# Last attention layer: the mixing matmul with the aggregates as stationary operand

## The chip, the cores and the metric

One Trainium2 chip, one of its cores. The metric is the device time of one execution in microseconds (us); the median over several executions counts. The engines of the core are named as in the profile: PE is TensorE, with PEld for its weight loads, DVE is VectorE, ACT is ScalarE, POOL is GpSimd, and SP is SyncE, which issues most of the DMAs. The trace is that of one profiled execution of the kernel before.

## The reference, cut to what matters

Four graph layers stand one behind the other, each with a residual and a LayerNorm. The first is a stack of five attention layers over 50000 nodes and 25000 edges, sorted by target; the change is in the fifth.

```python
def _gat_layer(x, src, dst, edge_attr_full, W, att, b, ew, eb):
    edge_emb = edge_attr_full @ ew.T + eb
    xw = x @ W
    xj = xw[src].reshape(-1, H, D) + edge_emb.reshape(-1, H, D)
    ...
    msg = xj * alpha[..., None]
    aggr = jax.ops.segment_sum(msg, dst, num_segments=N)
    return aggr.mean(axis=1) + b
...
for l in range(5):
    h = _gat_layer(h, src, dst, edge_attr_full, weights[l], atts[l], ...)
    if l < 4:
        h = jax.nn.relu(h)
```

So the fifth layer has no relu: its result is the mean over two heads of the mixed aggregates plus a bias `b` of 128 values. D is 128, H is 2, an edge has 16 features.

## The kernel before, in words

`gat_layer` (L1117) is called five times; `last` is true in the fifth call. The edges stand in 196 tiles of 128; the loop goes over 98 pairs of tiles, and seven pairs make a group, so there are 14 groups. Every engine has its own instruction list, written out in full, and the lists meet only at semaphores. A step of the loop, for pair i:

- POOL gathers the source rows of the pair into `gat_G` by two indirect DMAs (L777). It starts the layer with 17 pairs at once and then waits for the aggregation of earlier pairs.
- ACT `weigh` (L1488): four activations write `gat_Gw`, the source rows times their attention weights. At k = 5 and 6 of a group (k counts its pairs) ACT weighs two pairs in one step, at k = 3 and 4 none, else one.
- DVE `one_hot` (L1348, L1355) writes the one-hot matrix of targets and adds the nodes' own rows into `gat_Gw` in four instructions.
- PE `aggregate` (L1594, L1595): for each tile two matmuls with a half of `gat_Gw` as weights and one with the weighed edge features `gat_wex` as weights. Each float32 matmul stands in the trace as two passes, each a weight load and a matmul instruction, so `aggregate` has 12 passes of 128 columns.
- ACT `evict` copies the sums to `gat_aggT` (L1496) and `gat_aggE` (L1498).
- PE `mix` (L1606, L1607): weights `gat_wh` of each head, then `gat_ewT`, over the 256 columns of the pair, six passes. The result has features on partitions and nodes on columns, in one buffer `gat_psZ`.
- ACT `relu` (L1503) adds the bias of each feature and writes `gat_hT`. In the last layer the function is Identity.
- PE `to_rows` (L1617 in the last layer) turns the two tiles of `gat_hT`, one pass each; ACT `to_rows` (L1512) writes the rows, and SP stores them (L1242) to `gat_out`.
- DVE `pieces` (L1361, L1364) takes the first and last column of each tile's sums for the runs that cross tiles.

Once in a group DVE works out the attention weights of the next one: `source_scores` (L1268), `own_scores` and `scores` (L1280 to L1309), `weights` (L1316 to L1324) and `take_weights` (L1330). Between `weights` and `take_weights` PE turns the result (`turn_weights`, L1579); in PE's list that stands between `aggregate` of pair k = 5 and the mixing of pair k = 4, and ACT's double `weigh` of the next group's first pair stands behind the rows of that step.

In its step i PE does `aggregate(i)`, `mix(i-1)`, `to_rows(i-2)`; ACT does `evict(i)`, `relu(i-1)`, `to_rows(i-2)` and then `weigh` for a later pair. Behind the loop a tail joins the runs that cross tiles and scatters 196 corrected rows.

Of the kernel before, what the change touches and what calls it, by code (L numbers as in the profile page):

```python
# [15 lines left out]
P = 128  # L16
D = 128
# [1099 lines left out]
def gat_layer(nc, K, I, l):  # L1117

    C, H = K.cols, GAT_HEADS  # L1120
    NP, NG, PG = C // 2, C // GM, GM // 2
    E2 = H * EDGE_F
    last = l == GAT_LAYERS - 1
    table, first, w = (K.gat_out, 0, D) if last else (K.tables[l + 1], K.rows, ROWW)
    RG, RS, RO, RR, RA = 3, 6, 6, 5, 4
# [5 lines left out]
    with ExitStack() as ctx:  # L1131
# [23 lines left out]
            "seq", "fill_out", "fill_in", "ox_in", "sq", "own_turned", "own_scored", "scores_turned", "step", "to_exp", "exped", "alphas", "alphas_turned", "al",  # L1155
            "weighed", "wex", "looped", "agg", "aggT", "aggE", "mixed", "hT", "rowed", "rows_done", "pieces", "sc", "st_in",
            "weights", "weights_turned", "wc", "px", "pe", "pie_turned", "pieE_turned", "pr", "prE", "cw", "ox_weighed", "comb", "summed", "aggX", "zx",
            "hTx", "rows_x", "ox", "xsc", "scattered", "padded", "zeroed", "stored"))
        g_in = [A.sem(f"g_in{j}") for j in range(RG)]
        stats_out, kept = A.sem("stats_out"), A.sem("kept")  # L1160
        mk_in, ex_in = [A.sem(f"mk_in{j}") for j in range(2)], [A.sem(f"ex_in{j}") for j in range(2)]
# [11 lines left out]
        with nc.Block(no_gpsimd_drain=True) as block:  # L1173
# [18 lines left out]
            @block.sync  # L1192
            def _(eng):
                def load_group(g):
                    j = g % 2
                    if g >= 2:
                        eng.wait_ge(s.alphas, g - 1)
                        eng.wait_ge(s.wex, g - 1)
                    for h in range(H):
                        eng.dma_start(mk[h * GM:(h + 1) * GM, j, :, :].rearrange("p k q -> p (k q)"), K.mk_dram[g * GM:(g + 1) * GM, :]  # L1200
                                      ).then_inc(mk_in[j], 16)
                    eng.dma_start(ex[:, j, :, :], I.ex_pad[:, g * GM:(g + 1) * GM, :]).then_inc(ex_in[j], 16)

                def load_own(i):
                    if i >= RO:
                        eng.wait_ge(s.looped, i - RO + 1)
                    eng.dma_start(own[:, i % RO, :, :], rows_of(K.tables[l], K.rows, i)).then_inc(own_in[i % RO], 16)

                def store_ends():
                    eng.wait_ge(kept, NG)  # L1210
                    with nc.allow_non_contiguous_dma(reason="two columns of each tile"):
                        for h in range(H):
                            for k in range(3):
                                eng.dma_start(K.stats_dram[h, k, :, :].rearrange("(g t) e -> t g e", t=GM), ends[h * GM:(h + 1) * GM, :, k, :]
                                              ).then_inc(stats_out, 16)

                with nc.allow_non_contiguous_dma(reason="two columns of each tile"):
                    if l > 0:
                        eng.wait_ge(s.seq, 3)
                        eng.dma_start(K.fill_dram, seq4[:, :]).then_inc(s.fill_out, 16)  # L1220
                        eng.wait_ge(s.fill_out, 16)
                        for j in range(2):
                            for h in range(H):
                                eng.dma_start(fill[h * GM:(h + 1) * GM, :, j, :],
                                              K.fill_dram[2 * j + h, :].rearrange("(g t e) -> t g e", t=GM, e=2)).then_inc(s.fill_in, 16)
                    else:
                        for h, (a, b) in enumerate(half):
                            eng.dma_start(K.ox[0:b - a, h, :], K.tables[0][K.rows:K.rows + C * P, :].rearrange(
                                "(t q) w -> t q w", q=P)[a:b, 0, :]).then_inc(s.ox_in, 16)
                load_group(0)  # L1230
                for i in range(RO - 1):
                    load_own(i)
                load_group(1)
                for i in range(NP + 3):
                    g, k = divmod(i, PG)
                    if i + RO - 1 < NP:
                        load_own(i + RO - 1)
                    if i == NP - 9:
                        store_ends()
                    if i >= 3:  # L1240
                        eng.wait_ge(s.rows_done, i - 2)
                        eng.dma_start(rows_of(table, first, i - 3), rows[:, (i - 3) % RR, :, :]).then_inc(row_out[(i - 3) % RR], 16)  # L1242
                    if i < NP and k == 0 and 1 <= g < NG - 1:
                        load_group(g + 1)
                    if i == NP - 7:
                        eng.wait_ge(stats_out, 16 * 3 * H)
                        for k in range(3):
                            eng.dma_start(st[:, k, :], K.stats_dram[:, k, :, :].rearrange("h t e -> h (t e)")).then_inc(s.st_in, 16)

            @block.vector  # L1250
            def _(eng):
                step = Order(eng, s.step)
                eng.memset(wex[:, :, :, E2:P], 0.0).then_inc(s.padded, 1)
                eng.memset(prE[:, :, :, :, :], 0.0).then_inc(s.zeroed, 1)
                if l > 0:
                    eng.memset(seq4[:, :], 0.0).then_inc(s.seq, 1)
# [215 lines left out]
            def _(eng):  # L1472
# [18 lines left out]
                def evict(i):  # L1491
                    eng.wait_ge(s.agg, i + 1)
                    if i >= RA:
                        eng.wait_ge(s.px, i - RA + 1)
                        eng.wait_ge(s.pe, i - RA + 1)
                    eng.activation(aggT[:, i % RA, :, :, :].rearrange("p t h q -> p (t h q)"), psG[i % 2][:, :], ACT.Copy  # L1496
                                   ).then_inc(s.aggT, 1)
                    eng.activation(aggE[:, i % RA, :, :].rearrange("p t q -> p (t q)"), psE[i % 2][:, 0:2 * P],  # L1498
                                   ACT.Copy).then_inc(s.aggE, 1)

                def relu(i):
                    eng.wait_ge(s.mixed, i + 1)
                    eng.activation(hT[:, i % RA, :], psZ[:, 0:2 * P], ACT.Identity if last else ACT.Relu,  # L1503
                                   bias=K.gat_bias[:, l:l + 1]).then_inc(s.hT, 1)
# [24 lines left out]
                for i in range(NP + 2):  # L1529
                    g, k = divmod(i, PG)  # L1530
                    if i == NP - 3:
                        eng.wait_ge(s.to_exp, NG + 1)
                        eng.activation(p[:, 0, :], p[:, 0, :], ACT.Exp).then_inc(s.exped, 1)
                    if i < NP:
                        evict(i)
                    if 1 <= i and i - 1 < NP:
                        relu(i - 1)
                    if i == NP + 1:
                        carried(0, P)
                    if 2 <= i:  # L1540
                        to_rows(i - 2)
                    if i < NP and k == 3 + late(g) and g + 1 < NG:
                        exp(g + 1)
                    for ahead in {3: (), 4: (), 5: (2, 3), 6: (3, 4)}.get(k, (4,)):
                        if i + ahead < NP:
                            weigh(i + ahead)
# [11 lines left out]
            def _(eng):  # L1558
# [40 lines left out]
                def mix(i):  # L1599
# [5 lines left out]
                    for h in range(H):  # L1605
                        eng.matmul(o, K.gat_wh[:, l, h, :], aggT[:, i % RA, :, h, :], start=(h == 0), stop=False)  # L1606
                    eng.matmul(o, K.gat_ewT[:, l, :], aggE[:, i % RA, :, :].rearrange("p t q -> p (t q)"), start=False, stop=True  # L1607
                               ).then_inc(s.mixed, 1)

                def to_rows(i):  # L1610
                    eng.wait_ge(s.hT, i + 1)
                    if i >= 2:
                        eng.wait_ge(s.rows_done, i - 1)
                    for t in range(2):
                        o, of = psR[i % 2][:, t * w:(t + 1) * w], hT[:, i % RA, t * P:(t + 1) * P]
                        if last:
                            mm = eng.transpose(o, of, K.ident[:, :])  # L1617
                        else:
                            mm = eng.matmul(o, of, K.ident_v[:, l + 1, :], start=True, stop=True)  # L1619
                    mm.then_inc(s.rowed, 1)  # L1620

                turn_own(0).then_inc(s.own_turned, 1)
# [3 lines left out]
                for i in range(NP + 2):  # L1626
# [12 lines left out]
                                mm = eng.transpose(psT[:, (e0 * H + h) * D:(e0 * H + h + 1) * D], pie[:, h, e0, 0:P], K.ident[:, :])  # L1639
                        mm.then_inc(s.pie_turned, 1)  # L1640
                    if 1 <= i and i - 1 < NP:
                        mix(i - 1)
                    if i == NP:
                        eng.wait_ge(s.pr, 1)
                        eng.wait_ge(s.pe, P // 2)
# [5 lines left out]
                                at = 2 * E2 + (n * 3 + j) * H  # L1651
                                mm = eng.transpose(psT[0:b - a, at:at + H], of[:, 0, 2 * a + e0:2 * b:2], K.ident[0:H, 0:H])
                        mm.then_inc(s.weights_turned, 1)
                    if 2 <= i:
                        to_rows(i - 2)

                eng.wait_ge(s.px, NP)
# [29 lines left out]
                for h in range(H):  # L1687
                    mm = eng.matmul(psE[0][0:E2, P:C], prE[0:m, 1, 0, h, :], K.ident[0:m, 0:m], start=False, stop=(h == H - 1))
                mm.then_inc(s.summed, 1)
                eng.wait_ge(s.hT, NP)  # L1690
                eng.wait_ge(s.aggX, 2)
                for h in range(H):
                    eng.matmul(psZ[:, 0:C], K.gat_wh[:, l, h, :], aggX[:, h, :], start=(h == 0), stop=False)
# [1381 lines left out]
def gnn_stack(nc, I, out, rows, cols):  # L3075

    L, C = GAT_LAYERS, cols
    with ExitStack() as ctx:
# [3 lines left out]
        def dram(name, shape, dt=F32):  # L3082
            return nc.dram_tensor(name, shape, dt, kind="Internal").ap()

        K.tables = [dram(f"table{l}", (rows + (K.slots if l < L else P * C), ROWW if l < L else D)) for l in range(L + 3)]
        K.gat_out, K.resid = dram("gat_out", (P * C, D)), dram("resid", (P * C, D))
        K.hgt_q, K.cat_si = dram("hgt_q", (P * C, HGT_Q)), dram("cat_si", (P * C, CAT_TYPES * CAT_S))
        K.row_of = dram("row_of", (rows, 1), I32)
        K.mk_dram = dram("tile_masks", (cols, len(MASKS) * P))  # L3090
# [112 lines left out]
```

## Time and profile before

| what | value |
|---|---|
| median of 3 executions | 5804.4 us (5788.89 to 5819.51) |
| the profiled execution, its own time | 5825.94 us |
| its span in the trace | 5824.2 us |
| granted TensorE clock, mean over the span | 0.87 of full speed |
| last attention layer in the trace | about 3341 to 3724 us |
| groups 2 to 13 of that layer | one about every 22.5 us |

The time of the execution and its span differ by 1.7 us. A line of the timeline has the start in us, the duration in us, engine, line, operation, output<-inputs with shapes and the count of merged instructions; in brackets stands the idle time of the engine just before it and what ended it.

### The profile page before, as it was taken

How to read it: one execution, taken by the hardware profiler on the slowest of the kernel's cores; microseconds unless marked ns; L12 is line 12 of the kernel's file. 1: busy time of each engine (PE TensorE's matmuls, PEld its weight loads, DVE VectorE, ACT ScalarE, POOL GpSimd, SP SyncE). 2: the span in 40 equal slices, each digit the busy share in tenths (PEclk: the TensorE clock that was granted, in tenths of full speed). 3: DMA queues.
4: the chain of work that ended last, by engine and by line, in shares of the span. 5: the costliest groups of instructions: out<-in, count | busy, mean ns of one | idle time of the engine just before them, and what ended most of it. 6: DMA issues, size and time to landing. Idle time of an engine off the chain costs nothing. (4 is left out here: it accounts for less than half of the span.)

```text
span 5824.2 us, 103069 instructions
## 1 busy us (share of the span) xinstructions
PE 4627.4 (79%) x28203; PEld 3959.4 (68%) x28203; DVE 4271.9 (73%) x16158; ACT 3428.5 (59%) x9440; POOL 3200.5 (55%) x3003
## 2 busy tenths in 40 slices
PE   4888888889985987969969879776986757678565
PEld 3777777777774986959959768644766746566465
DVE  4677777878995877868868778784667857557654
ACT  1676667767773876858858768544763435556300
POOL 0766676666666636636556366124543366455266
PEclk6899999999996998989989989756997878899755
DMA  2898776555553644535535445586654657645222
GB/s 70 164 194 191 190 192 191 196 188 193 188 180 94 147 100 124 144 83 143 133 91 143 98 126 145 144 248 174 139 118 124 174 139 208 163 110 114 58 81 77
DMA packets 1111724, 841.45 MB, mean 144 GB/s; under 512 B 210586, under 2 KB 1063678, under 8 KB 1110832
## 3 DMA queue, kind: packets, MB, share of 16 engines
q1 hardware_dynamic: 1030852, 706.29, 45.3%
q0 software_dynamic: 77040, 128.08, 9.5%
q8 instruction: 236, 3.87, 0.3%
q14 instruction: 332, 2.72, 0.2%
q10 hardware_dynamic: 3264, 0.50, 0.1%
HBM read 390.83 MB, written 448.11 MB: 144 GB/s over the span
## 5 line engine op out<-in xcount | busy, mean ns | idle before, releaser
L777 POOL DMA_INDIRECT gat_G<-table,k_src_row x980 | 1042.1, 1063 | 532.7 <-PE gat_psE L1595 284.2
L1355 DVE SCALAR_TENSOR_TENSOR gat_Gw<-gat_own,gat_al,gat_Gw 128x128 f32<-128x128 f32 x1960 | 555.2, 339 | 153.6 <-ACT gat_Gw L1488 113.9
L1594 PE MATMUL gat_psG<-gat_ends_at,gat_Gw 128*128 128x128 f32 x3920 | 616.0, 280 | 38.7 <-issue 19.1
L1488 ACT ACTIVATE gat_Gw<-gat_G,gat_al 128x128 f32<-128x128 f32 x1960 | 612.2, 405 | 24.9 <-issue 22.8
L1594 PEld LDWEIGHTS gat_psG<-gat_ends_at,gat_Gw 128*128 128x128 f32 x3920 | 526.6, 195 | 51.6 <-issue 37.3
L467 POOL TENSOR_TENSOR nodes_rstd<-nodes_var,k_half 128x14 f32<-128x14 f32 x138 | 360.5, 2612 | 349.9 <-DVE nodes_var L533 336.1
L1606 PE MATMUL gat_psZ<-gat_aggT,t_gat_wh 128*128 128x256 f32 x1960 | 520.6, 388 | 4.4 <-ACT gat_hT L1503 3.0
L1496 ACT ACTIVATE gat_aggT<-gat_psG 128x512 f32<-128x512 f32 x490 | 292.6, 597 | 227.9 <-PE gat_psE L1595 103.8
L1595 PE MATMUL gat_psE<-gat_ends_at,gat_wex 128*128 128x128 f32 x1960 | 383.7, 278 | 0.0
L702 ACT ACTIVATE nodes_rows<-nodes_psR 128x396 f32<-128x396 f32 x528 | 263.3, 499 | 176.1 <-PE nodes_psR L623 116.2
L1606 PEld LDWEIGHTS gat_psZ<-gat_aggT,t_gat_wh 128*128 128x128 f32 x1960 | 336.9, 192 | 39.8 <-issue 6.4
L1503 ACT ACTIVATE gat_hT<-gat_psZ,t_gat_bias 128x256 f32<-128x256 f32 x490 | 233.9, 477 | 122.7 <-PE gat_psZ L1607 68.3
L1595 PEld LDWEIGHTS gat_psE<-gat_ends_at,gat_wex 128*128 128x128 f32 x1960 | 302.6, 195 | 0.0
L777 POOL DMA_INDIRECT nodes_xg<-in_x,first_dst_tm x196 | 198.3, 1012 | 177.3 <-issue 177.3
L1607 PE MATMUL gat_psZ<-gat_aggE,t_gat_ewT 128*128 128x256 f32 x980 | 293.8, 382 | 0.0
L623 PEld LDWEIGHTS nodes_psR<-t_ident_v,nodes_hTa 128*128 128x128 f32 x1584 | 231.4, 199 | 75.6 <-issue 10.0
L777 POOL DMA_INDIRECT cat_edge_G<-table,k_src_row x196 | 196.3, 1001 | 148.6 <-ACT cat_edge_hm L1993 108.9
L777 POOL DMA_INDIRECT hgt_edge_G<-table,k_src_row x196 | 188.0, 959 | 137.4 <-ACT hgt_edge_hm L1993 78.7
L2960 POOL DMA_INDIRECT out<-cat_sums_rows,k_node_tm x196 | 200.1, 1021 | 109.9 <-issue 58.1
L2175 PE MATMUL cat_edge_psO<-k_cat_wu,cat_edge_hT 128*128 128x296 f32 x784 | 223.3, 428 | 35.8 <-ACT cat_edge_hT L2001 27.4
L777 POOL DMA_INDIRECT gcn_G<-table,k_src_row x196 | 187.9, 958 | 116.1 <-issue 45.2
L1619 PEld LDWEIGHTS gat_psR<-t_ident_v,gat_hT 128*128 128x128 f32 x1568 | 236.2, 190 | 19.9
(667 smaller groups left out, 14068.5 us busy)
## 6 DMA issues: line engine op xcount, KB each, us to landing
table<-nodes_rows SPq DMA_DIRECT2D x660, 198.0 KB
table<-nodes_n SPq DMA_DIRECT2D x396, 192.0 KB
gat_own<-table SPq DMA_DIRECT2D x490, 132.0 KB
table<-gat_rows SPq DMA_DIRECT2D x392, 132.0 KB
nodes_x<-in_x SPq DMA_DIRECT2D x132, 192.0 KB
out<-nodes_x_out SPq DMA_DIRECT2D x132, 192.0 KB
gat_ex<-in_ex_pad SPq DMA_DIRECT2D x70, 336.0 KB
gat_G<-table,k_src_row POOLq DMA_INDIRECT x980
```

Of the source, the lines that this page charges most:

```text
L467: eng.tensor_tensor(rstd[:, k % 3, :], var[:, k % 3, :], K.half[:, 0:M], ALU.pow).then_inc(s.pow, 1)
L702: eng.activation(rows[:, l - 1, b % 2, :, :], wide(psR[l % 2], T, ROWW), ACT.Copy).then_inc(s.rows_out, 1)
L777: eng.indirect_dma_start(to, None, table, bass.IndirectOffsetOnAxis(ap=index, axis=0)).then_inc(sem, 16)
L1355: ins = eng.scalar_tensor_tensor(Gw[:, i % RS, t, h, :], own[:, i % RO, t, 0:D], al[:, g % 2, 1, a:a + 1], Gw[:, i % RS, t, h, :], ALU.mul ...
L1488: ins = eng.activation(Gw[:, i % RS, t, h, :], G[:, g % RG, 2 * k + t, 0:D], ACT.Copy, scale=al[:, g % 2, 0, a:a + 1])
L1496: eng.activation(aggT[:, i % RA, :, :, :].rearrange("p t h q -> p (t h q)"), psG[i % 2][:, :], ACT.Copy).then_inc(s.aggT, 1)
L1503: eng.activation(hT[:, i % RA, :], psZ[:, 0:2 * P], ACT.Identity if last else ACT.Relu, bias=K.gat_bias[:, l:l + 1]).then_inc(s.hT, 1)
L1594: eng.matmul(o[:, h * P:(h + 1) * P], Gw[:, i % RS, t, h, :], ends_at[:, i % RS, t, :], start=True, stop=True)
L1595: mm = eng.matmul(psE[i % 2][:, t * P:(t + 1) * P], wex[:, g % 2, c, :], ends_at[:, i % RS, t, :], start=True, stop=True)
L1606: eng.matmul(o, K.gat_wh[:, l, h, :], aggT[:, i % RA, :, h, :], start=(h == 0), stop=False)
L1607: eng.matmul(o, K.gat_ewT[:, l, :], aggE[:, i % RA, :, :].rearrange("p t q -> p (t q)"), start=False, stop=True).then_inc(s.mixed, 1)
L1619: mm = eng.matmul(o, of, K.ident_v[:, l + 1, :], start=True, stop=True)
```

## The change

In the last layer the mixing matmul is turned round: the aggregates become the stationary operand and the layer's weights the moving one, so the result has nodes on partitions, as the rows are stored. For each of the two tiles of a pair there are two matmuls with `gat_aggT` as weights and one with the edge part `gat_aggE` as weights, of 128 columns each. The bias becomes row 32 of `gat_ewT`, and row 32 of `gat_aggE` is set to one once; `evict` then writes rows 0 to 31 alone. `relu` and PE's `to_rows` are left out of the loop; ACT's `to_rows(i-1)` stands where `relu(i-1)` stood. The other four layers keep their instructions.

```diff
@@ SP, ahead of everything else of the layer
+                if last:
+                    with nc.allow_non_contiguous_dma(reason="one column of bias"):
+                        eng.dma_start(K.bias_row.rearrange("o d -> d o"), K.gat_bias[:, l:l + 1]).then_inc(s.bias_out, 16)
+                    eng.wait_ge(s.bias_out, 16)
+                    eng.dma_start(K.gat_ewT[E2:E2 + 1, l, :], K.bias_row).then_inc(s.bias_in, 16)
@@ DVE, between the two memsets
                 eng.memset(wex[:, :, :, E2:P], 0.0).then_inc(s.padded, 1)
+                if last:
+                    eng.memset(aggE[E2:E2 + 1, :, :, :], 1.0).then_inc(s.ones, 1)
@@ ACT, evict and the loop
+                    m = E2 if last else P
+                    eng.activation(aggE[0:m, i % RA, :, :].rearrange("p t q -> p (t q)"), psE[i % 2][0:m, 0:2 * P],
...
-                    if 1 <= i and i - 1 < NP:
+                    if not last and 1 <= i and i - 1 < NP:
                         relu(i - 1)
+                    if last and 1 <= i and i - 1 < NP:
+                        to_rows(i - 1)
                     if i == NP + 1:
                         carried(0, P)
-                    if 2 <= i:
+                    if not last and 2 <= i:
                         to_rows(i - 2)
@@ PE
+                def mix_in_rows(i):
+                    if i == 0:
+                        eng.wait_ge(s.bias_in, 16)
+                        eng.wait_ge(s.ones, 1)
+                    eng.wait_ge(s.aggT, i + 1)
+                    eng.wait_ge(s.aggE, i + 1)
+                    if i >= 2:
+                        eng.wait_ge(s.rows_done, i - 1)
+                    for t in range(2):
+                        o = psR[i % 2][:, t * D:(t + 1) * D]
+                        for h in range(H):
+                            eng.matmul(o, aggT[:, i % RA, t, h, :], K.gat_wh[:, l, h, :], start=(h == 0), stop=False)
+                        mm = eng.matmul(o, aggE[0:E2 + 1, i % RA, t, :], K.gat_ewT[0:E2 + 1, l, :], start=False, stop=True)
+                    mm.then_inc(s.rowed, 1)
...
                     if 1 <= i and i - 1 < NP:
-                        mix(i - 1)
+                        (mix_in_rows if last else mix)(i - 1)
...
-                    if 2 <= i:
+                    if not last and 2 <= i:
                         to_rows(i - 2)
...
-                eng.wait_ge(s.hT, NP)
+                if not last:
+                    eng.wait_ge(s.hT, NP)
```

## Rows read from the trace of the kernel before

**Rows 1.** Busy time by engine, ten groups of the last layer.

```profile
core 0: us, PE busy (x) PEld busy (x) DVE busy (x) ACT busy (x) POOL busy (x), PEclk, DMA share, GB/s
3430.90:3656.74 225.84, 215.28 (x1449) 192.03 (x1448) 199.43 (x751) 187.22 (x571) 138.59 (x136) 1.00 0.54 145
```

**Rows 2.** What DVE waited for, 3420 to 3690: us in total, times, longest.

```profile
DVE gat_Gw L1355 <- ACT gat_Gw L1488: 21.7, 24, 1.8
```

**Rows 3.** Timeline of DVE, one group and the boundary to the next.

```profile
3498.84 1.14 DVE L1355 SCALAR_TENSOR_TENSOR gat_Gw<-gat_own,gat_al,gat_Gw 128x128 f32<-128x128 f32 x4 [1.17 <-ACT gat_Gw L1488]
...
3517.00 0.28 DVE L1324 TENSOR_TENSOR gat_alB<-gat_alB,gat_mk 28x128 f32<-28x128 f32 x1
...
3519.52 0.42 DVE L1348 TENSOR_TENSOR gat_ends_at<-k_iota,k_endpos 128x256 f32<-128x256 f32 x1
3521.10 1.14 DVE L1355 SCALAR_TENSOR_TENSOR gat_Gw<-gat_own,gat_al,gat_Gw 128x128 f32<-128x128 f32 x4 [1.17 <-ACT gat_Gw L1488]
...
3523.96 0.41 DVE L1348 TENSOR_TENSOR gat_ends_at<-k_iota,k_endpos 128x256 f32<-128x256 f32 x1
...
3524.82 1.14 DVE L1355 SCALAR_TENSOR_TENSOR gat_Gw<-gat_own,gat_al,gat_Gw 128x128 f32<-128x128 f32 x4 [0.45 <-ACT gat_Gw L1488]
```

**Rows 4.** Timeline of PE's weight loads at the same boundary.

```profile
3517.33 0.20 PEld L1579 LDWEIGHTS gat_psT<-k_ident,gat_alB 28*128 28x128 f32 x2 [0.31 <-issue]
3517.57 0.73 PEld L1606 LDWEIGHTS gat_psZ<-gat_aggT,t_gat_wh 128*128 128x128 f32 x4
3518.32 0.41 PEld L1607 LDWEIGHTS gat_psZ<-gat_aggE,t_gat_ewT 128*128 128x128 f32 x2
3518.75 0.36 PEld L1617 LDWEIGHTS gat_psR<-k_ident,gat_hT 128*128 128x128 f32 x2
3519.08 0.53 PEld L1594 LDWEIGHTS gat_psG<-gat_ends_at,gat_Gw 128*128 128x128 f32 x4
3519.52 0.30 PEld L1595 LDWEIGHTS gat_psE<-gat_ends_at,gat_wex 128*128 128x128 f32 x2
```

**Rows 5.** Timeline of ACT at the same boundary.

```profile
3519.17 0.47 ACT L1503 ACTIVATE gat_hT<-gat_psZ,t_gat_bias 128x256 f32<-128x256 f32 x1 [0.85 <-issue]
...
3519.80 2.44 ACT L1488 ACTIVATE gat_Gw<-gat_G,gat_al 128x128 f32<-128x128 f32 x8
3522.14 0.58 ACT L1496 ACTIVATE gat_aggT<-gat_psG 128x512 f32<-128x512 f32 x1
...
3522.88 0.47 ACT L1503 ACTIVATE gat_hT<-gat_psZ,t_gat_bias 128x256 f32<-128x256 f32 x1
3523.23 0.39 ACT L1512 ACTIVATE gat_rows<-gat_psR 128x256 f32<-128x256 f32 x1
3523.50 2.45 ACT L1488 ACTIVATE gat_Gw<-gat_G,gat_al 128x128 f32<-128x128 f32 x8
```

**Rows 6.** Timeline of DVE at the start of the layer.

```profile
3341.55 2.30 DVE L1253 MEMSET gat_wex<- 128x2688 f32 x1 [6.19 <-PEq L83]
...
3351.57 0.41 DVE L1280 TENSOR_TENSOR gat_vb<-gat_psT,gat_mk 28x256 f32<-28x256 f32 x1 [5.66 <-DMA gat_mk<-tile_masks]
...
3360.78 0.20 DVE L1268 TENSOR_TENSOR gat_sq<-gat_G,t_edge_sc 128x28 f32<-128x28 f32 x1 [5.69 <-DMA gat_G<-table,k_src_row]
```

**Rows 7.** Timeline of SP's DMA issues at the start of the layer.

```profile
3345.94 0.26 SPq L1220 DMA_DIRECT2D fill<-gat_seq  x1
3347.26 1.70 SPq L1224 DMA_DIRECT2D gat_fill<-fill  x4
3349.00 0.83 SPq L1200 DMA_DIRECT2D gat_mk<-tile_masks  x2
```

**Rows 8.** Timeline of ACT: the start of the loop, and the tail.

```profile
3382.43 0.60 ACT L1496 ACTIVATE gat_aggT<-gat_psG 128x512 f32<-128x512 f32 x1 [9.42 <-remote]
...
3705.40 0.38 ACT L1512 ACTIVATE gat_rows<-gat_psR 128x256 f32<-128x256 f32 x1 [1.81 <-PE gat_psR L1617]
3705.68 0.68 ACT L1520 ACTIVATE gat_comb<-t_ox,gat_wc 128x128 f32<-128x128 f32 x2
```

More of the change, by code:

```diff
@@ L1157, in gat_layer @@
             "weights", "weights_turned", "wc", "px", "pe", "pie_turned", "pieE_turned", "pr", "prE", "cw", "ox_weighed", "comb", "summed", "aggX", "zx",
-            "hTx", "rows_x", "ox", "xsc", "scattered", "padded", "zeroed", "stored"))
+            "hTx", "rows_x", "ox", "xsc", "scattered", "padded", "zeroed", "stored", "bias_out", "bias_in", "ones"))
         g_in = [A.sem(f"g_in{j}") for j in range(RG)]
@@ L1497, in evict @@
                                    ).then_inc(s.aggT, 1)
-                    eng.activation(aggE[:, i % RA, :, :].rearrange("p t q -> p (t q)"), psE[i % 2][:, 0:2 * P],
+                    m = E2 if last else P
+                    eng.activation(aggE[0:m, i % RA, :, :].rearrange("p t q -> p (t q)"), psE[i % 2][0:m, 0:2 * P],
                                    ACT.Copy).then_inc(s.aggE, 1)
@@ L1615, in to_rows @@
                         o, of = psR[i % 2][:, t * w:(t + 1) * w], hT[:, i % RA, t * P:(t + 1) * P]
[L1616 to L1619, printed above, removed]
+                        mm = eng.matmul(o, of, K.ident_v[:, l + 1, :], start=True, stop=True)
                     mm.then_inc(s.rowed, 1)
@@ L3087, in gnn_stack @@
         K.gat_out, K.resid = dram("gat_out", (P * C, D)), dram("resid", (P * C, D))
+        K.bias_row = dram("bias_row", (1, D))
         K.hgt_q, K.cat_si = dram("hgt_q", (P * C, HGT_Q)), dram("cat_si", (P * C, CAT_TYPES * CAT_S))
```

## The prediction, as it went on record

> **What bounds the kernel now.** The change is in one layer of five, from about 3341 to 3724 us of a span of 5824, so I read that stage alone. First the busy times of ten groups in its middle [rows 1]: in 225.84 us PE is busy 215.28, DVE 199.43, ACT 187.22, POOL 138.59, and the TensorE clock is at its full 2.4 GHz (1.00). By this sum PE would be the bound. But the ends of matmuls in a trace are modelled, so I counted PE's work by the starts of its weight loads [rows 4]: `aggregate`'s passes follow each other every 0.11 us (four from 3519.08 to 3519.52), so 12 of them take 1.32; the six passes of `mix` take from 3517.57 to 3518.75, 1.18; the two turns of `to_rows` until 3519.08, 0.33. A pair is 2.83 us. With five one-pass turns of scores and weights in a group, 0.12 each (3517.33 to 3517.57 for two), a group is 7 x 2.83 + 0.6 = 20.4 us. A group takes 22.26 (3498.84 to 3521.10) [rows 3]. PE has 1.9 us to spare in each.
>
> Second, what DVE waited for: in 270 us only 21.7, all of it for ACT's weighed rows, 24 times [rows 2], about twice in a group. Its timeline shows both waits at the boundary of two groups, 1.17 and 0.45 us [rows 3]; from 3524.82 until the next boundary DVE has no wait worth a row, because it works out the next group's attention weights there. So DVE sets the pace: 22.26 - 1.62 = 20.6 us of a group are its own work with the latencies between its dependent steps, which the change does not touch. What the change is worth is read from the two waits.
>
> Third, what stands behind them. DVE ends the weights of the next group at 3517.00 + 0.28 [rows 3]. PE, which had waited 0.31 us for that, turns them from 3517.33 and mixes from 3517.57; the last mixing pass gives way to the next load at 3518.75 [rows 4], and ACT's `relu` starts at 3519.17, 0.42 later. `relu` and `to_rows` take ACT 0.63 to 3519.80; `to_rows` alone 0.27 (3523.23 to 3523.50), so `relu` about 0.36; then it weighs eight tiles' halves [rows 5]. DVE has its inputs 1.30 after 3519.80, at 3521.10, though it was ready at 3519.52 + 0.42 = 3519.94 [rows 3]. The second wait is ACT alone: from 3519.80 to 3523.50 it is continuously at work, and DVE gets the third pair's first rows 1.32 after that, at 3524.82 [rows 3, 5].
>
> **The change part by part.** *Mixing passes.* Six passes of 256 columns become twelve of 128, each with weights of its own. The trace has no such pass of `gat_aggT`, but `aggregate`'s are of the same shape, with new weights each, at 0.11 us [rows 4]. Below, a pass could cost half of one of 256 columns, 1.18 / 12 = 0.098; above, all of one, 1.18 / 6 = 0.197. I take 0.11, the row of the same form: 12 x 0.11 = 1.32 us, 0.14 more than `mix`. The edge pass has 33 rows where `aggregate`'s have 128; I take no gain for it, and the range of 0.098 to 0.11 covers one.
>
> The Trainium skill, "TensorE: Matmul & The Clock Gate", section "Back-to-back issue gap", gives the spacing in a stream of weight loads and matmuls as about 81 ns at 128 columns and 131 ns at 512, so a column is dearer in short passes. An estimate from that page, 98 ns at 256 columns by a straight line, makes the new mixing 12 x 81 / (6 x 98) = 1.66 times the old one, 1.96 us in place of 1.32; the trace speaks against it, for its own 128-column passes run at 0.11 where 256-column ones run at 0.197.
>
> *PE's turns* go, 0.33 us a pair, and PE has 1.32 + 1.32 = 2.64 in a pair, 7 x 2.64 + 0.6 = 19.1 in a group, further below DVE. This is worth nothing by itself, as PE only waits longer. *PSUM.* `mix` waited for `relu` of the pair before, as `gat_psZ` is one buffer; now two buffers alternate. PE's list waits for DVE at the boundary anyway, so nothing is counted.
>
> *First wait.* The chain from the turned weights is 0.14 longer on PE and 0.36 shorter on ACT: weighing starts at 3519.58 in place of 3519.80 and DVE at 3520.88. Gain 0.22.
>
> *Second wait.* ACT's chain is 2.34 for the eight weighings (3519.80 to 3522.14), 0.74 for `evict` (to 3522.88), 0.27 for rows, and 1.32 [rows 5]: 3519.58 + 2.34 + 0.74 + 0.27 + 1.32 = 3524.25. DVE would be ready at 3523.96 + 0.41 - 0.22 = 3524.15 [rows 3], so 0.10 of the wait stays. DVE starts its third pair 3524.82 - 3524.25 = 0.57 earlier in all. The rows that ACT moves there must be ready: PE ends the second mixing after `aggregate` and 12 passes from about 3518.9, that is 3518.9 + 1.32 + 1.32 + 0.42 = 3521.96, and ACT wants them at 3522.66; 0.7 us cover.
>
> *After that* DVE runs without a wait to the next boundary, so 0.57 stands for a whole group. There are 13 boundaries between 14 groups: 13 x 0.57 = 7.4 us.
>
> *Tail.* ACT's rows of a late pair stand between DVE's last weights and the first weighing of carried rows, 3705.40 to 3705.68 [rows 8]; in the new order they come before. Gain 0.3.
>
> *Start, SP.* The bias goes to DRAM and back, ahead of everything on SP's queue: the load of the first masks, edges and own rows stand behind it. SP issued nothing until 3345.94 [rows 7], as it waited for DVE's scan. A write with a wait takes between 1.32 (the write of `fill` to the issue behind it) and 2.6 (masks issued at 3349.00, used at 3351.57 [rows 6, 7]). From 3341.6 that ends at 3344.2 at the latest, with 0.4 for the second issue at 3344.6: hidden by the scan, at least 1.3 us spare. The second one's landing is not waited for until the first mixing, tens of us later.
>
> *Start, DVE.* The new memset has 4 x 2 x 128 = 1024 elements on one partition; 2688 took 2.30 [rows 6], so 0.9 us, and not over 2.30. It delays the scan, then SP, then the first scores by as much. DVE waits 5.69 us there for gathers [rows 6], which POOL issues without it. Cost nothing; without that cover 0.9. Storing 32 partitions in place of 128 in `evict` changes no column, so nothing.
>
> **Sum.** 7.4 + 0.3 = 7.7 us. The profiled execution would go from 5825.9 to 5818.2; the median of the runs shown is 21.5 lower than that execution, and I apply the difference to it: 5804.4 - 7.7 = 5797. About 0.5% (29 us) is what a measurement of this kernel can tell from no change, so this counts as the same.
>
> **The rivals.** *All of DVE's waits go.* Then 21.7 + 0.3 us [rows 2] come off: 5782. For it speaks that ACT and PE both get lighter by more than the waits; against it that 0.94 of the first wait is a chain from DVE's own weights over PE and ACT back to DVE, which has only lost a relu. Chance 0.12.
>
> *Nothing comes off.* The saved activation is given back, because the 12 passes or their results take 0.05 us a pass longer than I think: 5804. At 12 x 0.157 = 1.18 + 0.36 + 0.35 the whole gain at a boundary is gone. Chance 0.20.
>
> *Short passes are dear: slower.* If a pass of 128 columns with `gat_aggT` as weights costs what one of 256 does, 0.197, the mixing takes 2.36, a pair 3.68 on PE and a group 7 x 3.68 + 0.6 = 26.4 in place of 22.26: 14 x 4.1 = +58, 5862. Halfway, at 1.84 a mixing, a group is 7 x 3.16 + 0.6 = 22.7, 14 x 0.5 = +7, 5811. PE becomes the bound from about (22.26 - 0.6) / 7 - 1.32 = 1.77 us, or 0.148 a pass. Against it: `aggregate` in the same loop [rows 4]. Chance 0.07, half of it near the far price. The page of the Trainium skill named above is on this side: its 1.96 would make a group 7 x 3.28 + 0.6 = 23.6 and the time 5804 + 14 x 1.3 = 5823.
>
> *The start gets worse.* At the start of the loop ACT stands still for 9.42 us with a remote releaser while gathers go on [rows 8]; I read that as instructions that arrive late. The new lists have other lengths, so such a stall can be longer, or land elsewhere: once more of it is +9.4, 5806 with the gain. Chance 0.06; the same the other way is inside the first rival.
>
> **How the numbers follow.** The forecast holds 0.55, with 5790 to 5804 as its own range: pass prices of 0.098 to 0.13 and the scatter of a median. From 5782 to 5806 all but the slow case is held; with the scatter of the runs before (15 us either way, about half of that for a median of three) I give 5774 to 5814. Faster by over 0.5% needs 29 us, more than all of DVE's waits: 0.04, for a shorter stall on top of the first rival. Slower by over 0.5%: 0.035 from the dear passes and 0.015 for longer stalls. Same: 0.91.
>
> **What would show it.** In the profile after: twelve mixing passes at 0.11 us each and no L1617 in the loop; DVE's waits for ACT at a boundary near 0.95 and 0.1 us; a group near 21.7 us; PE's wait at the turned weights longer than 0.31; ACT busy 98 x 0.47 = 46 us less in the layer; SP's first `fill` about 0.9 us later against the layer's start, and DVE's wait for gathers shorter by that. The prediction is wrong if passes are at 0.15 or more, if DVE no longer waits at the boundary, or if the start of the layer differs by several us.

## The result and the profile after

The changed kernel takes 5846.51 us (median of 10 executions) beside 5791.37 for the kernel before on the same chip; the ratio is 1.0084, 95% interval 1.0067 to 1.0101. It is slower by 0.84%, clear of the noise, and above the range of the prediction. The profiled execution took 5852.44 us, its span is 5850.7.

The same ten groups as [rows 1], of the kernel after:

```profile
3430.90:3656.74 225.84, 225.84 (x1569) 193.42 (x1568) 181.47 (x678) 152.63 (x454) 127.68 (x127) 1.00 0.51 132
```

PE is busy all the time, and DVE and ACT do less in the same stretch, as fewer pairs get through. PE's weight loads show why; they answer to [rows 4]. One pair:

```profile
3522.38 0.52 PEld L1604 LDWEIGHTS gat_psG<-gat_ends_at,gat_Gw 128*128 128x128 f32 x4
3522.82 0.30 PEld L1605 LDWEIGHTS gat_psE<-gat_ends_at,gat_wex 128*128 128x128 f32 x2
3523.04 0.53 PEld L1604 LDWEIGHTS gat_psG<-gat_ends_at,gat_Gw 128*128 128x128 f32 x4
3523.49 0.30 PEld L1605 LDWEIGHTS gat_psE<-gat_ends_at,gat_wex 128*128 128x128 f32 x2
3523.71 0.53 PEld L1631 LDWEIGHTS gat_psR<-t_gat_wh,gat_aggT 128*128 128x128 f32 x4
3524.36 0.29 PEld L1632 LDWEIGHTS gat_psR<-t_gat_ewT,gat_aggE 33*128 33x128 f32 x2
3524.78 0.52 PEld L1631 LDWEIGHTS gat_psR<-t_gat_wh,gat_aggT 128*128 128x128 f32 x4
3525.42 0.29 PEld L1632 LDWEIGHTS gat_psR<-t_gat_ewT,gat_aggE 33*128 33x128 f32 x2
3525.83 0.52 PEld L1604 LDWEIGHTS gat_psG<-gat_ends_at,gat_Gw 128*128 128x128 f32 x4
```

Read the starts. `aggregate` is as before, 12 passes in 1.33 us (3522.38 to 3523.71). The mixing takes 2.12 (to 3525.83), not 1.32. Four passes of `gat_aggT` should take 4 x 0.11 = 0.44, but 0.65 pass until the edge passes start (3523.71 to 3524.36); two edge passes should take 0.22, but 0.42 pass until the next. Each time the weights go from 128 rows to 33 or back, about 0.20 us are added: four times a pair, 0.8 us. A pair takes 1.33 + 2.12 = 3.45 us on PE, so a group 7 x 3.45 + 0.6 = 24.75. The copies of the attention weights, one in a group, come 24.93 us apart:

```profile
3513.14 0.22 DVE L1337 COPY gat_al<-gat_psT 128x56 f32<-128x56 f32 x1
3516.83 1.14 DVE L1362 SCALAR_TENSOR_TENSOR gat_Gw<-gat_own,gat_al,gat_Gw 128x128 f32<-128x128 f32 x4 [2.48 <-ACT gat_Gw L1495]
...
3520.28 1.14 DVE L1362 SCALAR_TENSOR_TENSOR gat_Gw<-gat_own,gat_al,gat_Gw 128x128 f32<-128x128 f32 x4 [0.20 <-ACT gat_Gw L1495]
...
3533.56 0.41 DVE L1323 TENSOR_TENSOR_SCAN gat_f<-gat_mk,gat_ee 28x128 f32<-28x128 f32 x1 [1.38 <-issue]
...
3538.07 0.22 DVE L1337 COPY gat_al<-gat_psT 128x56 f32<-128x56 f32 x1
```

Beside [rows 3], the first wait grew from 1.17 to 2.48, and a third, for the exponential, is new. DVE now waits for ACT, and ACT for PE: from 3430 to 3655 ACT waited 41.2 us for PE's results, 12.7 before. What DVE waited for from 3420 to 3690, as in [rows 2]:

```profile
DVE gat_Gw L1362 <- ACT gat_Gw L1495: 26.8, 20, 2.5
DVE gat_f L1323 <- issue: 16.4, 11, 2.6
```

The layer, from the memset of `gat_seq` on DVE to the first load of the next stage, was 382.18 us and is 419.07, 36.9 more. That is less than the 55.1 between the medians. The profiled execution of before was itself 34.6 us above its median, so its trace can't tell where the other 18 lie; that stays open. The last twelve groups of it went from 22.51 us on average to 24.84: 28.0 us. Another 7.1 lie in the first interval between two of those copies, 38.54 before and 45.60 after. Part of that is the clock. Windows of 10 us at the same place of the layer, first of after and then of before (PE, PEld, DVE, ACT, POOL, then the granted clock):

```profile
3394.30:3404.30 10.00, 10.00 (x39) 8.21 (x38) 5.84 (x23) 3.25 (x9) 3.80 (x4) 0.50 0.27 72
3404.30:3414.30 10.00, 10.00 (x63) 8.91 (x62) 2.81 (x7) 3.15 (x8) 4.02 (x4) 0.85 0.30 77
```

```profile
3394.10:3404.10 10.00, 9.80 (x66) 8.91 (x65) 8.04 (x30) 6.67 (x20) 6.79 (x7) 1.00 0.40 111
```

PE comes out of the start at 1.2 GHz in both; before, the clock was at 2.4 by then, and after it stays at 1.2 for about 13 us longer (all of the first window and 3 us of the second, by its mean of 0.85). The clock isn't all of the 7.1: the version with 64 rows, further down, has the same gaps, its clock is back at 1.00 in the window of this place, 3390.90 to 3400.90, and it takes 43.23. So 4.7 come without the longer stay at 1.2 GHz, and about 2.4 are left for it, by one trace of each. At the start of the layer, SP (beside [rows 7]) and DVE (beside [rows 6]):

```profile
3339.75 0.34 SPq L1219 DMA_DIRECT2D bias_row<-t_gat_bias  x1
3347.74 0.24 SPq L1221 DMA_DIRECT2D t_gat_ewT<-bias_row  x1
3348.03 0.26 SPq L1225 DMA_DIRECT2D fill<-gat_seq  x1
3351.07 1.68 SPq L1229 DMA_DIRECT2D gat_fill<-fill  x4
```

```profile
3342.95 0.91 DVE L1260 MEMSET gat_aggE<- 1x1024 f32 x1 [0.27 <-issue]
...
3355.74 0.41 DVE L1287 TENSOR_TENSOR gat_vb<-gat_psT,gat_mk 28x256 f32<-28x256 f32 x1 [9.70 <-DMA gat_mk<-tile_masks]
...
3361.75 0.20 DVE L1275 TENSOR_TENSOR gat_sq<-gat_G,t_edge_sc 128x28 f32<-128x28 f32 x1 [2.50 <-DMA gat_G<-table,k_src_row]
```

The bias takes SP 8.0 us. DVE's wait for masks grows by 4.0, its wait for gathers shrinks by 3.2, and the first row store is 48.0 us behind the memset, 52.1 before. As rows are now made one step of the loop earlier, that alone doesn't show the trip hidden; the run without the bias below does.

### The profile page after: what moved, and what is told of

Same layout as the page of the kernel before. It is cut to its first block and busy times, and to the rows that moved or that the text cites. A ratio compares the mean times of both kernels' runs of the same rounds, so it can differ in the third digit from the quotient of the medians.

```text
span 5850.7 us, 103662 instructions
## 1 busy us (share of the span) xinstructions
PE 4680.7 (80%) x28595; PEld 3990.9 (68%) x28595; DVE 4284.3 (73%) x16159; ACT 3405.7 (58%) x9342; POOL 3212.8 (55%) x3003
## 5 line engine op out<-in xcount | busy, mean ns | idle before, releaser
L1616 PE MATMUL gat_psZ<-gat_aggT,t_gat_wh 128*128 128x256 f32 x1568 | 417.3, 389 | 8.8 <-ACT gat_hT L1511 8.8
L1616 PEld LDWEIGHTS gat_psZ<-gat_aggT,t_gat_wh 128*128 128x128 f32 x1568 | 270.0, 192 | 36.7 <-ACT gat_aggT L1503 7.4
L1520 ACT ACTIVATE gat_rows<-gat_psR 128x264 f32<-128x264 f32 (+1 forms) x490 | 192.4, 393 | 97.3 <-PE gat_psR L1632 50.3
L1511 ACT ACTIVATE gat_hT<-gat_psZ,t_gat_bias 128x256 f32<-128x256 f32 x392 | 186.7, 476 | 98.5 <-PE gat_psZ L1617 53.8
```

## The experiments

Theory A: each change of the weights' row count in PE's stream costs about 0.20 us. Theory B: the 128-column passes themselves, or accumulating over them, are dear. Ratios are to the kernel before, in executions on the same chip.

**All 128 rows in the edge pass.**

```diff
-                eng.memset(aggE[E2:E2 + 1, :, :, :], 1.0).then_inc(s.ones, 1)
+                eng.memset(aggE[:, :, :, :], 1.0).then_inc(s.ones, 1)
-     mm = eng.matmul(o, aggE[0:E2 + 1, i % RA, t, :], K.gat_ewT[0:E2 + 1, l, :], start=False, stop=True)
+     mm = eng.matmul(o, aggE[:, i % RA, t, :], K.gat_ewT[:, l, :], start=False, stop=True)
```

> The changed kernel, but the edge pass takes all 128 rows of gat_aggE and gat_ewT (rows 32 to 127 of gat_aggE are set to one once, rows 33 to 127 of gat_ewT are zero). Theory A, a change of the row count drains PE: in the changed kernel passes follow each other every 0.11 us, but 0.31 lie at each change from 128-row to 33-row weights and back, 0.20 too much, four times a pair. Then twelve passes take 1.32 us here, the gaps are gone, DVE sets the pace again, a group is about 21.7 us, and the kernel is 8 us faster than before: ratio 0.9987, where the changed one has 1.0084. Theory B, three matmuls accumulated into one place with new weights each are dear by themselves: the mixing stays at 2.12 us and the ratio at 1.0084.

5735.64 us, ratio 0.9992 (0.9977 to 1.0007). The mixing of one pair in its trace:

```profile
3480.52 0.53 PEld L1633 LDWEIGHTS gat_psR<-t_gat_wh,gat_aggT 128*128 128x128 f32 x4
3480.97 0.30 PEld L1634 LDWEIGHTS gat_psR<-t_gat_ewT,gat_aggE 128*128 128x128 f32 x2
3481.19 0.53 PEld L1633 LDWEIGHTS gat_psR<-t_gat_wh,gat_aggT 128*128 128x128 f32 x4
3481.64 0.30 PEld L1634 LDWEIGHTS gat_psR<-t_gat_ewT,gat_aggE 128*128 128x128 f32 x2
3481.86 0.53 PEld L1606 LDWEIGHTS gat_psG<-gat_ends_at,gat_Gw 128*128 128x128 f32 x4
```

(ACT also waits once for the memset; rows 33 to 127 of `gat_ewT` are zero, so the sums stay the same.) Twelve passes in 1.34 us, no gap, and the whole loss is gone. The passes stayed as narrow and as accumulated as they were, so theory B falls.

**33 rows, the second tile's edge pass first**, so the two edge parts stand side by side and a pair has two changes instead of four.

```diff
+     if t == 1:
+         eng.matmul(o, aggE[0:E2 + 1, i % RA, t, :], K.gat_ewT[0:E2 + 1, l, :], start=True, stop=False)
      for h in range(H): ...
-     mm = eng.matmul(o, aggE[0:E2 + 1, i % RA, t, :], K.gat_ewT[0:E2 + 1, l, :], start=False, stop=True)
+     if t == 0:
+         mm = eng.matmul(o, aggE[0:E2 + 1, i % RA, t, :], K.gat_ewT[0:E2 + 1, l, :], start=False, stop=True)
```

> The changed kernel with 33 rows, but the second tile's edge pass comes first in its sum, so both edge passes stand next to each other: two changes of the row count in a pair in place of four. Theory A: the mixing takes 1.32 + 2 x 0.20 = 1.72 us, a pair 3.04 on PE, a group about 22.1 us, the time within 10 us of before (ratio 0.998 to 1.002). Theory B: as the changed kernel, 2.12 us and 1.0084.

5734.6 us, 0.9993 (0.9979 to 1.0007). The mixing of one pair:

```profile
3401.40 0.53 PEld L1633 LDWEIGHTS gat_psR<-t_gat_wh,gat_aggT 128*128 128x128 f32 x4
3402.05 0.29 PEld L1635 LDWEIGHTS gat_psR<-t_gat_ewT,gat_aggE 33*128 33x128 f32 x2
3402.27 0.30 PEld L1631 LDWEIGHTS gat_psR<-t_gat_ewT,gat_aggE 33*128 33x128 f32 x2
3402.69 0.52 PEld L1633 LDWEIGHTS gat_psR<-t_gat_wh,gat_aggT 128*128 128x128 f32 x4
3403.14 0.52 PEld L1604 LDWEIGHTS gat_psG<-gat_ends_at,gat_Gw 128*128 128x128 f32 x4
```

The gaps stand at the two borders alone, 0.65 and 0.42 us, and none lies between the two 33-row passes. Behind the first one, groups take 22.1 to 22.3 us, all alike, with DVE waiting 16.0 us in 225. The gaps that are left aren't hidden: PE is busy all 225 us, and a pair of 3.08 us gives 7 x 3.08 + 0.6 = 22.2. PE sets the pace here too, with groups about as long as those of the kernel before (22.51).

**The kernel before with 32 rows in its edge matmul, in all five layers.**

```diff
-  eng.matmul(o, K.gat_ewT[:, l, :], aggE[:, i % RA, :, :]...
+  eng.matmul(o, K.gat_ewT[0:E2, l, :], aggE[0:E2, i % RA, :, :]...
```

> The kernel before in all but one thing: the edge matmul of mix takes 32 rows of gat_ewT and gat_aggE in place of 128, in all five layers; the sums are the same, as the other rows are zero. Theory A: two changes of the row count in a pair, +0.40 us on PE. In the four layers in which PE is busy all the time that is 4 x 98 x 0.40 = 157 us, in the last about 10: ratio 1.029. Theory B: no change, or a little faster, 1.000.

5868.68 us, 1.0241 (1.0219 to 1.0262): the kernel before becomes slower with nothing of the change in it but the row count. Its last layer:

```profile
3501.95 0.73 PEld L1606 LDWEIGHTS gat_psZ<-gat_aggT,t_gat_wh 128*128 128x128 f32 x4
3503.01 0.29 PEld L1607 LDWEIGHTS gat_psZ<-gat_aggE,t_gat_ewT 32*128 32x128 f32 x2 [0.33 <-issue]
3503.64 0.20 PEld L1617 LDWEIGHTS gat_psR<-k_ident,gat_hT 128*128 128x128 f32 x2 [0.33 <-issue]
```

Four passes of 256 columns take 1.06 us to the change, where [rows 4] has 0.75, and the two edge passes 0.63 in place of 0.43. So a change costs 0.2 to 0.3 us here. A pair (L1617 to L1617) takes 3.20 us, by [rows 4] 2.83: 0.37 x 490 pairs are 181 us, and 131 came. Layers 2, 3 and 4 take 29 to 31 us more each, of 36 by that sum; the last one, where PE had time to spare, 4.5.

**All 128 rows, no bias.** The two DMAs of the bias are left out, with the wait for them, so the last layer's rows lack the bias.

> As the kernel with 128 rows in the edge pass, but the bias is left out: no write of it to DRAM, no load back, and the rows of the last layer lack it. In the changed kernel SP's write and load stood from 3339.75 to 3347.74, longer than forecast, and DVE's wait for gathers fell from 5.69 to 2.50 us. If the start is hidden by the gathers: the same time as with the bias, within 2 us. If it is not, up to 5 us faster.

5727.52 us, 0.9985 (0.9974 to 0.9996). The layer is 373.2 us against 377.9 with the bias, and the first store stands 48.0 us behind the memset against 48.6. The difference is not at the start, and the intervals overlap: no cost of the trip is shown.

**64 and 96 rows in the edge pass**, on the all-rows version.

```diff
-     aggE[:, i % RA, t, :], K.gat_ewT[:, l, :]
+     aggE[0:64, i % RA, t, :], K.gat_ewT[0:64, l, :]      (and 0:96)
```

> The edge pass of the changed kernel with 64 rows in place of 33 (rows 33 to 63 of gat_ewT are zero, so the result is the same). Theory A1, every change of the weights' row count costs about 0.20 us: gaps of 0.31 us four times a pair as with 33 rows, mixing about 2.12 us, a pair 3.45, about 1.008 of the kernel before. Theory A2, only row counts of a quarter of the array or a little over are dear: 0.11 us throughout, mixing 1.34, ratio about 0.999.

> The same with 96 rows. Theory A1, every change of the row count costs about 0.20 us: about 1.008 and gaps of 0.31 us. Theory A3, only weights that take half of the array's rows or fewer are dear: 0.11 us throughout and about 0.999 here, while 64 rows are at 1.008.

64 rows: 5827.91 us, 1.0053 (1.0033 to 1.0073), groups of 24.93 as with 33. 96 rows: 5802.7, 1.0014 (0.9998 to 1.0029), with no gaps. First 64, then 96 rows:

```profile
3500.10 0.52 PEld L1633 LDWEIGHTS gat_psR<-t_gat_wh,gat_aggT 128*128 128x128 f32 x4
3500.74 0.29 PEld L1634 LDWEIGHTS gat_psR<-t_gat_ewT,gat_aggE 64*128 64x128 f32 x2
3501.16 0.52 PEld L1606 LDWEIGHTS gat_psG<-gat_ends_at,gat_Gw 128*128 128x128 f32 x4
```

```profile
3512.84 0.53 PEld L1633 LDWEIGHTS gat_psR<-t_gat_wh,gat_aggT 128*128 128x128 f32 x4
3513.29 0.30 PEld L1634 LDWEIGHTS gat_psR<-t_gat_ewT,gat_aggE 96*128 96x128 f32 x2
3513.51 0.53 PEld L1633 LDWEIGHTS gat_psR<-t_gat_wh,gat_aggT 128*128 128x128 f32 x4
```

0.64 and 0.42 with 64 rows, 0.45 and 0.22 with 96. So theory A has to be narrowed: a different row count alone costs nothing; weights of 32, 33 or 64 rows among those of 128 cost 0.20 or more at each border, those of 96 nothing. Where between 64 and 96 it begins, no run shows.
**All 128 rows, SP does not wait for the bias.** Its load back stands behind the masks and own rows.

```diff
-  eng.wait_ge(s.bias_out, 16); eng.dma_start(K.gat_ewT[E2:E2 + 1, l, :], K.bias_row)     (ahead of fill)
+  the same two lines behind load_group(1)
```

> All 128 rows in the edge pass, and SP does not wait for the bias: the write to DRAM is issued first, the load back only after the masks and own rows of the first groups. Theory S, the round trip is hidden by the wait for gathers: SP's fill goes out about 5 us earlier, DVE's wait for masks falls from 9.7 to about 5.7 us and its wait for gathers rises from 2.5 to about 5.7, the first row store stays 48 us behind the layer's fill memset, and the ratio is that of all 128 rows with the bias ahead, 0.999 (0.9985 to 1.000). Rival, the start pays for it: the first store comes 3 to 5 us earlier and the ratio is about 0.998 to 0.9985.

5800.69 us, 1.0007 (0.9994 to 1.0021). `fill` goes out 1.8 us behind its memset, not 3.8 as after; but the issue behind it follows 4.61 us later, in place of 1.32 in [rows 7], and DVE still waits 9.19 us for masks. Behind the bias the write of `fill` is slow in both places, 3.04 us in the kernel after and 4.61 here, against 1.33 in the version without the bias; why, no run shows. The first store stands at 49.85 us: nothing was to be gained.

**What holds the all-rows versions back.** Their groups are 21.5 to 21.7 us where nothing interferes, but others take 22 to 25. Four runs looked for the reason. In the first, ACT weighs ahead of the rows at k = 5:

```diff
   if i < NP: evict(i)
+  if k == 5 and last: weigh(i + 2), weigh(i + 3)
   to_rows(i - 1)
-  ... weigh(i + 2), weigh(i + 3)
```

> All 128 rows in the edge pass (bias ahead, as in the first run), and in the last layer ACT weighs the next group's first two pairs at k = 5 ahead of the rows of that step, not behind them. Theory R, what scatters the groups of the full-row kernels between 21.6 and 24 us is that weighing stands behind rows, which wait for a mixing that stands behind the turned weights: DVE's wait for weighed rows at a boundary falls to about 0.4 us, every group takes 21.2 to 21.7, the layer is 8 to 15 us shorter than with rows first and the ratio is 0.9965 to 0.998. Rival, the late boundaries come from somewhere else (gathers, own rows): the groups scatter as before and the ratio stays at 0.999 to 1.001.

5799.81 us, 1.0002 (0.9987 to 1.0016). The first wait of a boundary fell to 0.36 us as theory R has it, but a second of 1.37 came behind it, and the groups scatter as before, 21.3 to 23.3. The rival holds. The same order in all five layers, first in the kernel before, then with all 128 rows in the last layer:

> The kernel before, with the same order of ACT at k = 5 in all five layers: weighing ahead of relu and rows. Theory R: relu and rows, 0.63 us, and the mixing that they wait for leave the path of the first wait, 0.6 to 1.2 us at each of 13 boundaries in five layers, 40 to 75 us, ratio 0.987 to 0.993, less where a layer is bound by another engine. Rival: relu comes 2.4 us later, PE's next mixing waits for its buffer and gives the gain back, ratio 0.998 to 1.003.

> All 128 rows in the edge pass of the last layer, and weighing ahead at k = 5 in all five layers. If the two are additive, this is the run before with another 0.1 to 0.2% off; if the last layer's gain is the order alone, it equals the run before.

5844.98 us, 1.0077 (1.0057 to 1.0097), and 5841.43, 1.0064 (1.0043 to 1.0085). Both are slower. Where relu exists it must not stand behind the weighing: in the second layer of the kernel before, PE now waits 13.6 us, 15 times, for `gat_hT`, where it waited 0.2. Then eight row buffers in place of five (`RR`):

> All 128 rows in the edge pass, and eight buffers for ACT's rows in all five attention layers in place of five. In the full-row kernels ACT stands still for about 2.6 us once in a group ahead of its rows, and the trace names no releaser in the chip's own engines. Theory D, it waits for the store of the row buffer to land: the stops go, groups take 21.5 to 21.8 us throughout and the ratio is 0.996 to 0.998. Rival, the stops come from something else: they stay, at 9 or 10 in 225 us, and the ratio is that of all 128 rows with five buffers, 0.999 to 1.001.

5816.76 us, 1.0018 (1.0001 to 1.0036). The stops stay, so it is not the store of the rows; theory D falls. But this trace shows what a stop leads to, once in each group: DVE waits 3.57 us for weighed rows and PE 3.03 for DVE, and then the clock drops. Windows around one boundary:

```profile
3495.00:3500.00 5.00, 4.82 (x43) 4.59 (x42) 4.83 (x16) 1.97 (x5) 3.37 (x4) 1.00 0.51 129
3500.00:3505.00 5.00, 2.16 (x19) 1.97 (x19) 1.43 (x9) 2.93 (x10) 2.83 (x3) 1.00 0.48 117
3505.00:3510.00 5.00, 5.00 (x31) 4.80 (x32) 4.93 (x23) 4.07 (x14) 2.26 (x2) 0.66 0.60 171
```

PE stands still for 3 us in the second window, and in the third it works at a mean of 0.66. Eight boundaries from 3405 to 3585 have such a drop, and groups of 24 to 26 us; a ninth, at 3599, has a wait of PE of 2.90 us and none. The all-rows version with five buffers has two, behind waits of PE of 2.61 and 2.39 us. Before, after and the 64-row kernel have none from the third group on. Neither has the version without the bias, and its groups take 21.6 to 23.5 us all the same: groups spread without the clock as well. The stop itself, in the all-rows version:

```profile
3481.51 0.36 ACT L1508 ACTIVATE gat_aggE<-gat_psE 32x256 f32<-32x256 f32 x1
3484.47 0.38 ACT L1522 ACTIVATE gat_rows<-gat_psR 128x256 f32<-128x256 f32 x1 [2.61 <-remote]
```

The rows that ACT waits for were mixed by about 3482.2, by PE's loads above. Why they are taken 2.3 us later stays open. No version with its bias is faster than the kernel before: the best are at 0.9992 and 0.9993, and their intervals hold 1.

## Why the prediction was wrong

**The failed step** is the price of the mixing passes, "12 x 0.11 = 1.32 us". It was 2.12. I bounded a pass by its width, from both sides. What it costs here lies in its rows: "The edge pass has 33 rows where `aggregate`'s have 128; I take no gain for it." I looked at the row count only as something that might save time. The price of going from 128-row weights to 33-row ones and back, 0.20 us four times a pair, is not in the sum: 5.6 us in a group, more than the 3.2 that PE's forecast 19.1 left of 22.26. The trace of before has a sign of it, in the tail:

```profile
3705.90 0.14 PEld L1663 LDWEIGHTS gat_psG<-k_ident,gat_pie 128*68 128x68 f32 x2 [0.56 <-issue]
3706.24 0.11 PEld L1664 LDWEIGHTS gat_psR<-k_ident,gat_pieE 32*68 32x68 f32 x1 [0.20 <-issue]
3706.39 0.15 PEld L1663 LDWEIGHTS gat_psG<-k_ident,gat_pie 128*68 128x68 f32 x2
3706.73 0.11 PEld L1664 LDWEIGHTS gat_psR<-k_ident,gat_pieE 32*68 32x68 f32 x1 [0.20 <-issue]
```

Both times 0.20 us of idle stand ahead of the 32-row weights. That it is the same price is read from its size.

**The rival that short passes are dear** had the right sum by luck, for another reason. The twelve passes took 0.177 us on average, over its point of 0.148; by its own formula a group is 7 x (1.32 + 2.12) + 0.6 = 24.7, and 24.93 came. But a pass of `gat_aggT` costs 0.11. The Trainium skill, "TensorE: Matmul & The Clock Gate", section "Back-to-back issue gap", stood on this side with 1.96 us a mixing by an estimate; the traces speak against it, as twelve passes of 128 rows take 1.34.

**PE's turns** are gone from the loop, as said, but with the gaps PE has 3.45 in place of 2.83 a pair, and became the bound.

**The two waits of DVE** were forecast at 0.95 and 0.10 and a group near 21.7. After has 2.48 and 0.20 and 24.93. With the passes at 0.11, in the all-rows version, groups near 21.6 do occur, six of thirteen; but the mean of the last twelve is 22.30 against 22.51 before, 2.5 us in all and not 7.4. What the stops and the drops of the clock take of the rest was not measured apart.

**Tail.** Forecast 0.3 less; from the last copy of attention weights to the next stage it is 50.8 us, before 49.7.

**Start.** The memset took 0.91, forecast 0.9. The bias took 8.0 us, where I gave 2.6 as the most, since the row that I took, `fill`, is a different write; it was covered all the same, by the gathers and not by the scan. ACT's stop of 9.42 in [rows 8] is 8.56. That the first interval could grow by 7.1 us, by gaps and by a clock that stays low for longer, was in no case.

## What to carry to other kernels

Look at the row count of a stationary operand before its column count: in this stream of 128-row weights, a float32 matmul over 32, 33 or 64 rows cost 0.20 to 0.31 us on each side, and over 96 rows nothing, so pad it with zeros to 96 or 128 rows, or put all such passes side by side. When TensorE's load per step is close to that of the engine that sets the pace, a change that adds passes needs its rival "TensorE becomes the bound" priced by every property in which the new pass differs from the measured one. And freeing TensorE is not free by itself: in the two versions looked at here it then stood still for 2.4 to 3.2 us at eleven boundaries, and behind ten of them its clock fell to 1.2 GHz for a while.

## What the runs showed of the hardware

- Weights of 32, 33 or 64 rows beside those of 128: 0.20 us at each border behind 128-column passes, 0.31 behind 256-column ones. Weights of 96 rows: nothing.
- A DMA of 128 single elements from as many partitions into DRAM took 8.0 us with its wait, and a write issued while it runs took 4.61 to the next issue, in place of 1.32.
- Behind 2.4 to 3.0 us without matmuls, the next 5 us of a window had a granted clock of 0.66 on average, between the levels of 1.2 and 2.4 GHz.
